# Ranking rows by counts from the mask pass, and expanding the neighbour lists just ahead of the gathers

**Profiler page.** How to read it: one execution, slowest core, us unless ns; L and a number is a source line. 1 busy time by engine, 2 the same in 40 slices (tenths; PEclk the granted TensorE clock), 3 DMA queues, 4 the chain that set the end, 5 groups by cost and what they waited for, 6 DMA issues and landing times. The chain is left out here.

```text
span 4554.6 us, 139632 instructions
## 1 busy us (share of the span) xinstructions
PE 3223.6 (71%) x55988; PEld 2949.1 (65%) x55988; DVE 3749.7 (82%) x10303; ACT 2929.1 (64%) x6970; POOL 2580.5 (57%) x2564
## 2 busy tenths in 40 slices
PE   1111443278866987598868887698759875999797
PEld 1111222178866887488757877688758865988797
DVE  5666786699979998899888998899889968776666
ACT  4443332267766877677766776687767756677675
POOL 0013777657774777567755777477756776774000
PEclk9999555589987999799988998799979997999899
DMA  5556775556565666566655656566646544553221
GB/s 186 181 189 207 239 218 164 181 162 212 189 200 163 207 197 200 151 196 201 195 163 164 215 181 202 159 213 196 200 148 196 163 143 131 153 167 115 65 79 31
DMA packets 365761, 788.21 MB, mean 173 GB/s; under 512 B 95137, under 2 KB 180786, under 8 KB 365106
## 3 DMA queue, kind: packets, MB, share of 16 engines
q1 hardware_dynamic: 236082, 424.25, 29.2%
q0 software_dynamic: 129024, 354.98, 25.7%
HBM read 625.22 MB, written 153.76 MB: 171 GB/s over the span
## 5 line engine op out<-in xcount | busy, mean ns | idle before, releaser
L567 POOL DMA_INDIRECT gath<-table,sidx x2176 | 2186.7, 1005 | 1104.8 <-issue 622.2
L1227 ACT ACTIVATE rb<-srcb,kd 128x512 bf16<-128x512 f32 x2048 | 1424.7, 718 | 713.9 <-DVE gt L801 643.9
L1071 PE MATMUL acc<-val,gt 128*128 128x130 bf16 x24576 | 1673.7, 226 | 76.8 <-DVE gt L801 61.1
L1071 PEld LDWEIGHTS acc<-val,gt 128*128 128x128 bf16 x24576 | 1531.1, 100 | 150.4 <-DVE gt L801 78.1
L679 DVE TENSOR_REDUCE part<-gath 128x128 f32<-128x768 f32 (+6 forms) x768 | 1074.2, 1401 | 87.9 <-DMA gath<-table,sidx 87.9
L801 DVE TENSOR_TENSOR gt<-rb,maskq 128x512 bf16<-128x512 bf16 x2048 | 839.8, 418 | 230.3 <-PE acc L1071 161.6
L1087 PE MATMUL macc<-val,maskq 128*128 128x65 bf16 x24576 | 855.2, 195 | 67.6 <-issue 51.1
L1087 PEld LDWEIGHTS macc<-val,maskq 128*128 128x128 bf16 x24576 | 819.1, 99 | 74.2 <-issue 71.5
L980 PE MATMUL tps<-identb,mask_h 128*128 128x128 bf16 x2048 | 197.2, 253 | 468.7 <-ACT mask_h L1143 468.6
L980 PEld LDWEIGHTS tps<-identb,mask_h 128*128 128x128 bf16 x2048 | 149.7, 114 | 503.2 <-ACT mask_h L1143 485.5
L546 POOL DMA_INDIRECT idxs_d<-stage,ranku x128 | 130.4, 1019 | 352.9 <-DVE ranku L662 314.2
(11 more groups left out here) (157 smaller groups left out, 4025.4 us busy)
## 6 DMA issues: line engine op xcount, KB each, us to landing
adj_h<-adj SPq DMA_DIRECT2D x256, 512.0 KB
maskT_d<-mT SPq DMA_DIRECT2D x128, 512.0 KB
maskq<-maskT_d SPq DMA_DIRECT2D x128, 512.0 KB
gath<-table,sidx POOLq DMA_INDIRECT x2176
table<-outq SPq DMA_DIRECT2D x64, 512.0 KB, 3.3
srcb<-src_d SPq DMA_DIRECT2D x128, 256.0 KB
hpl<-rows_d SPq DMA_DIRECT2D x128, 130.0 KB, 2.3
hq<-rows_d SPq DMA_DIRECT2D x32, 520.0 KB
```

Of the source, the lines that this page charges most:

```text
L567: pool.indirect_dma_start(out=gath[g][:, i, :], out_offset=None, in_=table_h[0:2 * (k // NT + 1) * ROWS], in_offset=at(sidx[k % 6][:, firs ...
L1071: ins = mm(o, gt[n % D][:, t * P:(t + 1) * P], val[:, jt * H + h, part, :], start=(jt == 0 and part == 0 and t % 2 == 0), stop=(jt == NT - ...
L1227: a.activation(rb[n % DR][:], srcb[h % 2][:], ACT.Relu, bias=kd[b % 2][:, jt, h:h + 1], scale=BIG).then_inc(relu_ok, 1)
```

**Timings so far.**

- median of three runs: 4562.43 us (4562.18 to 4563.98)
- the profiled execution, its own time: 4556.2 us
- its span: 4554.6 us
- TensorE busy: 3223.6 us, 71%
- VectorE (DVE) busy: 3749.7 us, 82%
- ScalarE (ACT) busy: 2929.1 us, 64%
- GpSimd (POOL) busy: 2580.5 us, 57%
- list scatters, GpSimd: 128, 1019 ns each
- gathers, GpSimd: 2176, 1005 ns each

**Reference program.**

```python
def layer0(A, X, W, b):          # X is relu(layernorm(x)); S = 25
    mask = A != 0
    scores = jnp.where(mask, -jnp.arange(N), -inf)
    vals, idx = jax.lax.top_k(scores, S)
    feats = jax.vmap(lambda x, i: x[i])(X, idx)
    feats = jnp.where((vals > -inf)[..., None], feats, -inf)
    agg = feats.max(axis=2)
    degree = mask.sum(axis=-1)
    agg = jnp.where((degree <= S)[..., None], jnp.maximum(agg, 0.0), agg)
    return relu(concat([X, agg]) @ W + b)

def layer1(h, adj, ...):         # 4 heads of 64, adj is 0 or 1
    h = einsum('bnd,hde->bhne', h, W)
    weight = mask * (e_src[..., None] + e_dst[..., None, :])
    weight = where(adj == 0, -1e9, leaky_relu(weight, 0.01))
    dst = einsum('bhij,bhje->bhie', softmax(weight), h) + bias
    out = relu(dst) + h
    return layernorm_per_head(out) * gamma + beta

x = x + layer0(adj, relu(layernorm(x)))
x = x + layer1(relu(layernorm(x)), adj)
```

**Patch.** The list of a row that is ranked and scattered now holds its 25 largest group keys (one copy), not columns. The number of neighbours by which rows are ranked comes from the sums that the mask pass already writes (each neighbour adds 8 to a sum that is N without any; the count is capped at 25). A ranked tile's keys are expanded to columns by a new function, `columns`, in slots 5 to 10 of the step before its gathers, for as many columns as its slots say (11 to 25), with as many rounds of max8 as these need (2, 3 or 4), into `gidx`, which the gathers read. The ranked lists are loaded one step earlier. The row scatter of GpSimd stands ahead of a tile's three groups of gathers instead of behind the second; its list scatters come eight at a time in two steps instead of four at a time in four. The pieces of the pass that normalises x into the table stand three to five slots later. The fallback layer (`direct_layer0`), which does not run on these inputs, expands its lists too; its diff is left out.

```diff
--- before.py
+++ after.py
@@ -189,14 +189,14 @@
         mT = [sb(f"mT{i}", [P, NT, P], BF16) for i in range(2)]
         key = sb("key", [P, NG])
         k32 = sb("k32", [P, 32])
-        ki = sb("ki", [P, S], I32)
         b8 = sb("b8", [P, S], I32)
         an = sb("an", [P, S, GB], I32)
         cand = sb("cand", [P, S * GB])
         c32 = sb("c32", [P, 32])
         stage = [sb(f"stage{i}", [P, NT, IDW], U32) for i in range(2)]
         sidx = [sb(f"sidx{i}", [P, IDW], U32) for i in range(6)]
-        own = sb("own", [P, 1])
+        own = sb("own", [P, NT])
+        gidx = [sb(f"gidx{i}", [P, S], U32) for i in range(3)]
         levels = sb("levels", [P, IDW])
         room = sb("room", [P, IDW])
         below = sb("below", [P, P], BF16)
...
@@ -489,7 +489,7 @@
                 for j in STEPS:
                     i = j + 1
                     for s in range(NT):
-                        c = table_piece(j, s, 8)
+                        c = table_piece(j, s, 13)
                         if c is not None:
                             store_table(c)
                         c = table_piece(j, s, 0)
@@ -506,8 +506,8 @@
                                 sp.dma_start(table_g[:, N, half * C:(half + 1) * C], zero_b).then_inc(zero_out, 16)
                         if value_at(j, s, -3) is not None:
                             load_values(value_at(j, s, -3))
-                        if s == 6 and tile_at(j - LAG + 1) is not None:
-                            load_lists(j - LAG + 1)
+                        if s == 6 and tile_at(j - LAG + 2) is not None:
+                            load_lists(j - LAG + 2)
                         b = batch_at(j, FACTORS - 1)
                         if s == 12 and b is not None:
                             load_scores(b)
@@ -562,10 +562,12 @@
                 def gather_group(k, g):
 
                     free(pool, red_ok, 2 * ((k - 1) * NR + g + 1) if k else 0)
+                    if g == 0:
+                        pool.wait_ge(gidx_ok, k + 1)
                     first = gathered_before(k, g)
                     for i in range(group_size(k, g)):
                         pool.indirect_dma_start(out=gath[g][:, i, :], out_offset=None, in_=table_h[0:2 * (k // NT + 1) * ROWS],
-                                                in_offset=at(sidx[k % 6][:, first + i:first + i + 1])).then_inc(g_in[g], 16)
+                                                in_offset=at(gidx[k % 3][:, first + i:first + i + 1])).then_inc(g_in[g], 16)
 
                 def gathered_before(k, g):
                     return sum(group_size(k, i) for i in range(g))
@@ -577,13 +579,13 @@
                     if k % NT == 0:
                         wait_table(pool, k // NT)
                     gather_own(k)
+                    if k >= 3:
+                        scatter_row(k - 3)
                     for g in range(NR):
                         gather_group(k, g)
-                        if g == 1 and k >= 3:
-                            scatter_row(k - 3)
                     b, i = divmod(k + LAG - NT, NT)
-                    if i < 4 and 0 < b < B:
-                        for n in range(4 * i, 4 * i + 4):
+                    if i < 2 and 0 < b < B:
+                        for n in range(8 * i, 8 * i + 8):
                             scatter_lists(b, n)
                 for k in range(NB - 3, NB):
                     scatter_row(k)
@@ -592,7 +594,7 @@
             def _(dve):
                 v = nc.vector
                 link = Chain(dve, dve_c, fresh=True).link
-                top, rows, norm, quarter, whole = (Chain(dve, dve_c) for _ in range(5))
+                top, pick, rows, norm, quarter, whole = (Chain(dve, dve_c) for _ in range(6))
 
 
                 def first_neighbours(k, piece):
@@ -613,43 +615,56 @@
                             top.done(v.match_replace(out=key[:], in_to_replace=eight, in_values=key[:], imm_value=0.0))
                         else:
                             top.done(v.max(eight, key[:]))
-                    elif piece == 9:
-                        top.done(v.tensor_copy(ki[:], k32[:, 0:S]))
-                    elif piece == 10:
-
-                        v.tensor_scalar(b8[:], ki[:], 8, 3, ALU.logical_shift_right, ALU.logical_shift_left)
-                        top.done(v.tensor_tensor(an[:], over(ki[:], 2, [P, S, GB]), over(bitc[:], 1, [P, S, GB]),
-                                                 ALU.bitwise_and))
-                    elif piece == 11:
-                        top.done(v.tensor_tensor(cand[:].rearrange("p (s g) -> p s g", s=S), over(b8[:], 2, [P, S, GB]),
-                                                 over(ofsc[:], 1, [P, S, GB]), ALU.subtract))
-                    elif piece == 12:
-
-                        top.done(v.scalar_tensor_tensor(cand[:], an[:].rearrange("p s g -> p (s g)"), 0.0,
-                                                        cand[:], ALU.is_gt, ALU.mult))
-                    elif piece < 20:
-                        r, replace = divmod(piece - 13, 2)
-                        eight = c32[:, 8 * r:8 * r + 8]
-                        if replace:
-                            top.done(v.match_replace(out=cand[:], in_to_replace=eight, in_values=cand[:], imm_value=0.0))
-                        else:
-                            free(dve, idx_ok, k)
-                            top.done(v.max(eight, cand[:]))
                     else:
 
                         b, n = divmod(k, NT)
                         if n == 0:
                             free(dve, lists_out, (b - 1) * NT * 16)
-                        v.tensor_scalar(stage[b % 2][:, n, S:IDW], own[:], float(b * ROWS + n * P), None, ALU.add)
-                        v.tensor_scalar(stage[b % 2][:, n, 0:S], c32[:, 0:S], -2.0, float(2 * (b * ROWS + N)), ALU.mult, ALU.add)\
-                         .then_inc(idx_ok, 1)
+                        v.tensor_copy(stage[b % 2][:, n, 0:S], k32[:, 0:S]).then_inc(idx_ok, 1)
+                        dve.wait_ge(idx_ok, k + 1)
+
+                def columns(k, piece):
+                    pick.ready()
+                    b, n = divmod(k, NT)
+                    m = SLOTS[ORDER[n]]
+                    rounds = -(-m // 8)
+                    ki = sidx[k % 6][:, 0:m].bitcast(I32)
+                    cd, each8 = cand[:, 0:m * GB], cand[:, 0:m * GB].rearrange("p (s g) -> p s g", g=GB)
+                    if piece == 0:
+
+                        dve.wait_ge(sidx_in[k % 6], (k // 6 + 1) * 16)
+                        v.tensor_scalar(b8[:, 0:m], ki, 8, 3, ALU.logical_shift_right, ALU.logical_shift_left)
+                        pick.done(v.tensor_tensor(an[:, 0:m], over(ki, 2, [P, m, GB]), over(bitc[:], 1, [P, m, GB]),
+                                                  ALU.bitwise_and))
+                    elif piece == 1:
+                        pick.done(v.tensor_tensor(each8, over(b8[:, 0:m], 2, [P, m, GB]), over(ofsc[:], 1, [P, m, GB]),
+                                                  ALU.subtract))
+                    elif piece == 2:
+
+                        pick.done(v.scalar_tensor_tensor(cd, an[:, 0:m].rearrange("p s g -> p (s g)"), 0.0, cd,
+                                                         ALU.is_gt, ALU.mult))
+                    elif piece < 2 * rounds + 2:
+                        r, replace = divmod(piece - 3, 2)
+                        eight = c32[:, 8 * r:8 * r + 8]
+                        if replace:
+                            pick.done(v.match_replace(out=cd, in_to_replace=eight, in_values=cd, imm_value=0.0))
+                        else:
+                            free(dve, gidx_ok, k)
+                            pick.done(v.max(eight, cd))
+                    elif piece == 2 * rounds + 2:
+                        v.tensor_scalar(gidx[k % 3][:, 0:m], c32[:, 0:m], -2.0, float(2 * (b * ROWS + N)), ALU.mult, ALU.add)\
+                         .then_inc(gidx_ok, 1)
 
                 def row_ranks(b, piece):
                     if piece == 0:
 
                         dve.wait_ge(idx_ok, (b + 1) * NT)
-                        link(v.tensor_scalar(degs, stage[b % 2][:, :, 0:S], float(2 * (b * ROWS + N)), None, ALU.is_lt))
-                        link(v.tensor_reduce(rank[:], degs, AX_X, ALU.add))
+                        dve.wait_ge(mask_ok, 2 * (b + 1) * NT)
+                        v.tensor_scalar(stage[b % 2][:, :, S], own[:], float(b * ROWS), None, ALU.add)
+                        halves_of = chk[b % 2][:, 0, :].rearrange("p (k f) -> p k f", f=2)
+                        link(v.tensor_tensor(rank[:], halves_of[:, :, 0], halves_of[:, :, 1], ALU.add))
+                        link(v.tensor_scalar(rank[:], rank[:], -float(N), 0.125, ALU.add, ALU.mult))
+                        link(v.tensor_scalar(rank[:], rank[:], float(S), None, ALU.min))
                         v.tensor_tensor(onehot[:], over(rank[:], 1, [P, IDW, NT]), over(levels[:], 2, [P, IDW, NT]),
```

(136 more changed lines are left out.)

**Estimate beforehand.** The prediction took VectorE to set the 30.7 us step, with TensorE and GpSimd close behind. It summed 4562 - 120 - 48 - 5 + 10 + 5 to about 4404 us and predicted 4405 us, range 4340 to 4475.

**Outcome.** New time over old: 0.949, so faster.

The changed kernel takes 4328.34 us (median of four runs, 4323.24 to 4333.21) against 4562.31 us before: 234 us less, ratio 0.949 with a 95% interval of 0.9473 to 0.9506.

What follows compares the result with a forecast made beforehand.

Steps and rivals of the forecast that it cites:

- one term of 5 us: Before tile 20, where VectorE has slack: list work leaving there gains under 10 us, entered in the sum as 5 us.
- 48 us, 6 us a batch: Batch boundaries: with the row scatter ahead, 6 us of VectorE's 12.1 us wait for the scores' load regained in eight batches.
- 1.75 us a tile of list work saved: Expanding a tile on VectorE: 3.85 us falls to 2.2 us; with the small write of own rows gone, about 1.75 us saved.
- 120 us from it in the 86 steps: Some 86 steps where attention and expansion overlap: 120 us gained from list work, the rest lost to TensorE and GpSimd.
- 1.4 us counted for a step: Part of the 1.75 us a tile counted as gain in each of some 86 steps of overlapping attention and expansion.
- 5 us lost to list scatters eight at a time: Two steps of a batch: scatters need about 10 us, gather buffers absorb most, 5 us lost.
- 10 us lost where the list work arrives after the last mask tile: Last 20 steps: 2.6 us a step arrive where GpSimd fills the step and VectorE only 75%; about 10 us lost.
- The strongest way to the other side: GpSimd and TensorE hold 30 us steps, scatters stall 10 us a batch, last 20 steps lengthen: about 4590 us; slower 0.04.

**Why the direction was right and the size too small.**

**The main cause.** Two moves in the order of work made most of the 234 us; the shorter list work that the change is named after made about a quarter. Moving the row scatter ahead of the gathers is worth 103 us (4431.38 us with it put back in the changed kernel; 96 us when done alone in the old one). Moving the pieces of the table pass three to five slots later is worth 59 us (put back alone) to 73 us (done alone). Expanding only 11 to 25 columns instead of 25 is worth 58 us (4386.02 us with full width). By what each costs when undone alone, these add up to 219 of 234 us. A few us of each are uncertain, since the kernel before itself took 4549 to 4562 us on the chips of these runs.

**The forecast gave the moved pieces of the table pass no term.** They are the pass that loads x, normalises it and stores it into the table. For the stages before attention the forecast had one term of 5 us, for list work that leaves VectorE, where it has slack (under 10 us). What it says of the list work held: with the table pieces in either place the first stage, up to the first residual row, is only 8.1 us (448.1 to 440.0) or 3.4 us (387.4 to 384.0) shorter without it. The step that failed is the term left out: the first stage became 64.1 us shorter, and with nothing but the table pieces moved in the old kernel it became 60.7 us shorter. The next stage, up to the first attention edge, lost 26.0 us more; of these, 12.7 come back when the table pieces are put back alone and 17.3 when the row scatter is. The trace of before had shown why. VectorE between 203 and 232 us, one step: the statistics of x, with the idle time before them in brackets.

```profile
203.50 0.75 DVE L720 BATCH_NORM_STATS2 st<-outq 128x6 f32<-128x256 f32 x2 [3.69 <-DMA outq<-x]
...
212.89 0.75 DVE L720 BATCH_NORM_STATS2 st<-outq 128x6 f32<-128x256 f32 x2 [1.83 <-DMA outq<-x]
...
220.55 0.75 DVE L720 BATCH_NORM_STATS2 st<-outq 128x6 f32<-128x256 f32 x2 [3.84 <-DMA outq<-x]
```

ScalarE in the same step, and then the queue that issues those loads:

```profile
214.97 1.09 ACT L1191 ACTIVATE outq<-outq,nm,rs 128x256 f32<-128x256 f32 x2 [0.50 <-DVE nm L733]
```

```profile
208.88 0.37 SPq L487 DMA_DIRECT2D table<-outq  x1
209.29 0.47 SPq L483 DMA_DIRECT2D outq<-x  x1
...
216.08 0.38 SPq L487 DMA_DIRECT2D table<-outq  x1
216.50 0.47 SPq L483 DMA_DIRECT2D outq<-x  x1
```

VectorE waits for x, whose load was issued only 3.6 to 4.1 us earlier (209.29 to 212.89, 216.50 to 220.55), because it stood behind the store of the piece before it. The store waits for ScalarE, ScalarE for VectorE, VectorE for the load: a ring, twice in each step of 17.0 us. VectorE, busy only 61% of this stage (271.8 of 448.1 us), stands in the ring that sets its time. With the pieces three to five slots later the load passes ahead of the store, and a step takes 14.1 us. The Trainium skill (DMA: Bandwidth & Descriptors, Rules for kernel authors) advises to issue the DMA early, compute, and wait on its semaphore late; the trace agrees. Here a load was early only if what stood before it in its queue did not wait: with the table pieces moved alone, the waits of that queue for ScalarE's rows fell from 211.6 to 23.1 us between 60 and 380 us.

**The forecast counted 48 us, 6 us a batch, for the row scatter ahead of the gathers.** The mechanism was right: VectorE waits for the scores of a batch, whose load waits for the last row scatter. The term was mis-sized: moved alone in the old kernel the scatter is worth 96 us, put back in the changed kernel it costs 103 us. Half of the 12.1 us wait was taken off and no reason was given. VectorE stood 10.6 to 12.9 us at each of the five batches in the stage with all work and longer at two outside it (19.3 and 16.0 us), 96.2 us in all. In that stage the wait is worth its full length: with the row scatter put back the stage is 65.1 us longer, and 64.4 us of that wait are back. The forecast also missed a second wait on the same scatter, that of VectorE for a buffer of residual rows: 48.0 us over the kernel before, 42.2 of them outside the stage with all work, and none after the move. Outside that stage part of what is gained turns into waits for gathers: in the old kernel, with the scatter alone moved, these grew by 38 us. The chain, from the trace of before: the row scatter of GpSimd, the load of the scores on SyncE's queue, and VectorE.

```profile
1354.08 1.00 POOL L552 DMA_INDIRECT rows_d<-row,sidx  x1 [0.30 <-issue]
```
```profile
1356.91 0.38 SPq L421 DMA_DIRECT2D sd<-rows_d  x1
```
```profile
1360.25 0.22 DVE L744 COPY scol<-sd 128x64 f32<-128x64 f32 x1 [12.42 <-DMA sd<-rows_d]
```

VectorE was ready at 1347.8 us, ahead of the scatter itself; its whole later work stood behind the wait. After the change the three stand at 1232.67, 1238.51 and 1245.30 us, and the last has no idle time before it:

```profile
1245.30 0.22 DVE L759 COPY scol<-sd 128x64 f32<-128x64 f32 x1
```

**The forecast counted 1.75 us a tile of list work saved, and 120 us from it in the 86 steps of the stage with all work.** The duration was right: the rows of the list work add up to 586.0 us before and 357.7 us after, 1.78 us a tile. The gain was about half of what was counted. First, instructions that follow each other without waiting overlap, so the engine's busy time in that stage fell by only 112 us, 1.31 us a step. The Trainium skill (Perfetto Trace Analysis, Optimizing Scalar/DVE Operations) says that the profiled latency of an instruction holds a write-acknowledgement half that overlaps with the next; the trace agrees (181 us less busy over the span, for 228 us by durations). Second, with VectorE faster its waits for gathers and for TensorE rose: expanding all 25 columns puts the 112 us back and costs that stage 49.8 us (58 us in all), with 58 us less of these waits. Of 1.4 us counted for a step, 0.6 us came. So VectorE does not set the step alone, as the forecast had it. That this term was some 60 to 70 us too large hid about half of what the other two were too small by; that the total missed by only 77 us is in part luck.

**The forecast counted 5 us lost to list scatters eight at a time.** VectorE's waits for gathers rose by 79 us in the stage with all work, and most of them lie in the three or four steps from the first scatter of a batch on. But the load of the ranked lists waits for the scatters in SyncE's queue, and behind it stands the load of the scores from which ScalarE makes rb for the edges. With the scatters done in two steps this queue is free in time, and 39 us of VectorE's waits for rb are gone. Spreading the scatters over three steps brought 45.4 us of them back, took 46 us off the waits for gathers and made the kernel 11 us slower. What four at a time in four steps would cost in the changed kernel was not tried: the lists are loaded in the fourth of these steps.

**The forecast counted 10 us lost where the list work arrives after the last mask tile.** That stage is 5.2 us shorter. With the row scatter put back it is 17.5 us longer, so by this estimate the arriving work cost about 12 us beside it: this term was right in size, and the gain from the row scatter in the same stage was counted too small.

**The strongest way to the other side, a step held at 30 us by GpSimd and TensorE, did not come about.** The stage with all work fell by 128.3 us over 86 steps, from 30.5 to 29.1 us a step. The stalls behind the bunched scatters, a part of that case, did come, as told above, and were outweighed.

**What to carry to other kernels.**

Give every moved DMA, wait or slot of a diff a term of its own, also where the title names something else: here two moves of order were worth about 160 of 234 us. In a stage where no engine is full, follow the idle time of the busiest engine to a DMA, and ask when that DMA was issued and what stood before it in its queue. A wait of the busiest engine that comes once a batch, with all of its later work behind it, can be worth its full length when it goes (65.1 us of time for 64.4 us of wait here), while work taken off the same engine is worth only what the next limits leave (49.8 us for 112).

**What the hardware showed that was not expected.**

The landing of the 512 KB stores of the table took 3.3 us before and 6.5 us after (medians; 5.5 us with the table pieces alone moved). They now go out closer to other transfers: the DMA engines moved 185 GB/s between 40 and 380 us before, and 217 GB/s between 40 and 300 us after. That this is the reason is not shown. VectorE's waits for x in the first stage are no shorter (139.8 us before, 146.8 us after), though its work there fell by 74 us. The loads of x now wait for that landing (240.8 us on SyncE's queue between 60 and 380 us), which may be the next limit of the stage; no run tested it.
